# Attention kernel: the value products of two steps issued together at every second step, with a third probability buffer

**Profile.** The page is one execution under the profiler, slowest core; times in us unless marked ns, Lnnn a source line. Parts: engine busy times, 40 slices in busy tenths (PEclk is TensorE's granted clock), DMA queues, the critical chain, the costliest instruction groups (busy, mean ns, idle before and its releaser), DMA issues. The chain is left out here.

```text
span 1691.1 us, 24341 instructions
## 1 busy us (share of the span) xinstructions
PE 1487.7 (88%) x9384; PEld 1039.8 (61%) x9384; DVE 712.2 (42%) x1251; ACT 557.5 (33%) x818; POOL 218.0 (13%) x212
## 2 busy tenths in 40 slices
PE   2499999999969993799999999999366999999998
PEld 2378878788758882344444444444154888887886
DVE  6511112121244444678787787876044111111111
ACT  3621121212133331056566665666411111112120
POOL 5521120202000001000000000000121211102020
PEclk8589999999979996589999999999688999999999
DMA  5140102020146564816364453550373311010201
GB/s 168 60 159 26 50 6 68 0 74 0 50 143 175 152 179 111 93 29 95 59 99 75 76 102 59 97 78 31 102 221 135 143 34 42 13 62 6 68 0 62
DMA packets 108714, 135.20 MB, mean 80 GB/s; under 512 B 30288, under 2 KB 66848, under 8 KB 108000
## 3 DMA queue, kind: packets, MB, share of 16 engines
q1 hardware_dynamic: 99520, 101.65, 25.8%
q0 software_dynamic: 4704, 24.13, 5.1%
q10 hardware_dynamic: 4416, 8.39, 1.6%
HBM read 85.51 MB, written 48.10 MB: 79 GB/s over the span
## 5 line engine op out<-in xcount | busy, mean ns | idle before, releaser
L1076 ACT ACTIVATE a_probs<-a_pst 128x1024 f32<-128x1024 f32 (+3 forms) x384 | 296.3, 814 | 234.3 <-PE a_pst L1101 188.8
L1029 DVE TENSOR_REDUCE a_max_half<-a_psc 128x1 f32<-128x512 f32 (+2 forms) x448 | 266.3, 646 | 63.2 <-PE a_psc L1130 32.8
L1130 PE MATMUL a_psc<-a_ks,a_qs 48*128 48x512 f32 (+3 forms) x768 | 213.2, 418 | 58.4 <-DMA a_qs<-ql_scratch 38.0
L442 DVE TENSOR_TENSOR f_g<-f_sa,f_pb 128x512 f32<-128x512 f32 (+1 forms) x88 | 60.5, 687 | 430.1 <-ACT f_sa L483 430.1
L505 POOL TENSOR_TENSOR f_gl<-f_g,f_gh 128x512 fp32r<-128x512 f32 (+1 forms) x88 | 113.4, 1289 | 573.6 <-ACT f_gh L485 573.6
L483 ACT ACTIVATE f_sa<-f_pa 128x512 f32<-128x512 f32 (+1 forms) x88 | 52.6, 598 | 378.3 <-PE f_pb L526 378.3
L1152 PE MATMUL a_pst<-a_qs,a_ks 50*128 50x512 f32 (+3 forms) x768 | 163.1, 422 | 7.7 <-ACT a_probs L1076 6.7
L1130 PEld LDWEIGHTS a_psc<-a_ks,a_qs 48*128 48x128 f32 x768 | 100.8, 196 | 109.8 <-DVE a_max_half L1029 50.0
L1180 PE MATMUL a_po<-a_probs,a_vq 128*17 128x512 f32 (+3 forms) x1536 | 163.0, 496 | 0.0
L1152 PEld LDWEIGHTS a_pst<-a_qs,a_ks 50*128 50x128 f32 x768 | 73.2, 187 | 139.9 <-ACT a_probs L1076 110.9
L526 PE MATMUL f_pa<-f_xnh,w1h 128*128 128x512 f32 (+1 forms) x352 | 140.2, 398 | 2.8 <-DVE f_xnl L426 2.8
(11 more groups left out here) (158 smaller groups left out, 2275.1 us busy)
## 6 DMA issues: line engine op xcount, KB each, us to landing
a_ks<-kh_scratch SPq DMA_DIRECT2D x64, 128.0 KB, 6.9
a_qs<-qh_scratch SPq DMA_DIRECT2D x128, 64.0 KB, 6.0
o_scratch<-a_osb POOLq DMA_DIRECT2D x32, 256.0 KB, 4.7
f_res<-in_x SPq DMA_DIRECT2D x20, 256.0 KB, 2.7
f_res<-x_scratch SPq DMA_DIRECT2D x20, 256.0 KB, 2.6
f_xr<-in_x SPq DMA_DIRECT2D x18, 256.0 KB, 2.8
qxr<-x_scratch SPq DMA_DIRECT2D x18, 256.0 KB, 4.6
f_xr<-x_scratch SPq DMA_DIRECT2D x18, 256.0 KB, 2.7
```

What stands on the lines that cost most here:

```text
L442: nc.vector.tensor_tensor(g32[ht % 2][0:n, :], sa[ht % 2][0:n, :], pb[ht % 2][0:n, :], ALU.mult).then_inc(g_ok, 1)
L1029: nc.vector.tensor_reduce(to, scores, AX.X, ALU.max).then_inc(mx_ok, 1)
L1076: nc.scalar.activation(pr[g % 2][:, 2 * pair:2 * pair + 2, 0:width], pst[pair][:, :, 0:width], ACT.Exp, scale=SCALE).then_inc(ex_ok, 1)
L1130: last[x] = nc.tensor.matmul(outs[x][:, n, :], qs[q % RINGQ][at, i // HQ, p, i % HQ * P:(i % HQ + 1) * P], ks[q % RINGQ][at, p, half * HAL ...
```

**Timings so far.**

| | us |
|---|---|
| time, median of 3 runs (lowest to highest) | 1687.44 (1684.52 to 1729.62) |
| time of the profiled execution | 1692.79 |
| its span in the profile | 1691.1 |
| PE busy | 1487.7 (88%) |
| DVE busy | 712.2 (42%) |
| ACT busy | 557.5 (33%) |

**Reference program.**

```python
x = x + 0.5 * ffn(layernorm(x), w1, s1, w2, s2, w3, s3)   # 4-bit weights, hidden size 1376
x = x + attention(layernorm(x), wq, wk, wv, wo)           # 32 heads of 16 channels, rotary positions
x = x + 0.5 * ffn(layernorm(x), w1, s1, w2, s2, w3, s3)

def attention(x, wq, wk, wv, wo):
    ...
    scores = jnp.einsum('bqhd,bkhd->bhqk', xq, xk) * scale
    scores = jnp.where(causal[None, None], scores, NEG_INF)
    probs = jax.nn.softmax(scores.astype(jnp.float32), axis=-1)
    out = jnp.einsum('bhqk,bkhd->bqhd', probs, xv).reshape(B, T, C)
    return out @ wo.T
```

**Change tried.** A third probability buffer is added and the buffer of a step goes by its number modulo 3. At even steps no value product is issued; at odd steps those of the step before and of the step itself are issued one after the other. All matmuls, exponentials and maxima are the same in number and size.

```diff
-        pr = [sb(f"probs{i}", [P, 4, HALF], F32) for i in range(2)]
+        pr = [sb(f"probs{i}", [P, 4, HALF], F32) for i in range(3)]
...
-                        nc.scalar.activation(pr[g % 2][:, 2 * pair:2 * pair + 2, 0:width],
+                        nc.scalar.activation(pr[g % 3][:, 2 * pair:2 * pair + 2, 0:width],
                                              pst[pair][:, :, 0:width], ACT.Exp, scale=SCALE).then_inc(ex_ok, 1)
...
                         last = nc.tensor.matmul(po[32 * h:32 * h + ONES, q0 - half * HALF:HALF],
-                                                vq[q % 2][:, j, h, :], pr[g % 2][:, h, 0:width],
+                                                vq[q % 2][:, j, h, :], pr[g % 3][:, h, 0:width],
...
                         done = units(done, upto(g) if pair == 1 else (done + upto(g) + 1) // 2)
-                    values(g)
+                    if g % 2 == 1:
+                        values(g - 1)
+                        values(g)
```

**Forecast.** The prediction took PE to bound the stage, its order hanging together by short waits. 48 x 0.35 us lost less 96 x 0.12 us saved gave +5 us and a little more: 1694 us, range 1671 to 1716 us.

**Effect.** Change in run time: +8.4%.

| | before | changed |
|---|---|---|
| median of 4 runs, us (lowest to highest) | 1692.9 (1684.52 to 1729.62) | 1834.49 (1818.06 to 1840.08) |
| ratio to before, 95% interval | | 1.0838 (1.0732 to 1.0944) |
| span of the profiled execution, us | 1691.1 | 1829.7 |

A ratio leaves out the runs that took over 1.5% more than the fastest run of the same kernel.

A forecast was written before the change was run, and what follows sets the result against it.

The forecast's parts named there:

- PE bounds the stage: In the attention stage, PE is busy 95 of 100 us at the full granted clock, DVE 80 and ACT 63.
- short waits for DVE and ACT: In the step shown, the last unit waits for DVE until 920.54 and the value products start at 920.98.
- The saving of 0.12 us for each pair of steps: One switch between scores and values saved per two steps, about 0.12 us; over 96 pairs at most some 12 us.
- The working given for it: Values hold PE 0.98 us; two passes of 512 columns at 2.4 GHz are 0.85 us, the switch about 0.12 us.
- The added wait: Last of eight units in two steps waits for the fifth's reduction; values start at 4.27 us, not 3.92: 0.35 lost.
- A wide pair with eight units: About half of the double steps, 48 in the sum: each loses 0.35 us, less 0.12 us saved.
- Pairs with six or seven units: The double steps with fewer than eight units: should lose nothing and keep the 0.12 us saved.
- the terms: 48 x 0.35 less 96 x 0.12, or +5 us, a little more where ACT's output copy precedes an awaited exponential.
- that the clock stays: In the attention stage: no term of its own; the prediction only read PE there as at the full granted clock.

**Why the prediction was wrong.**

The prediction was 1694 us (1671 to 1716), no change to speak of; measured were 1834.49 us, 8.4% slower.

**The main cause is TensorE's clock.** The attention stage took 620 us in place of 478, at a mean granted clock of 0.71 in place of 0.99: about 360 us at 1.2 GHz where there had been 10. PE's idle time in the stage was 24 us after and 26 before, so it is the same work done slower, not more waiting. When matmuls were added to the changed kernel (each score matmul of the second pass issued twice), its clock stayed at 0.98 and it took 1742.03 us, 92 us less, with more work. The order before with the same extra matmuls took 1737.58 us. So once the clock is held, the two orders differ by less than 0.3%.

**That PE bounds the stage was right**, and also that its order hangs together by short waits for DVE and ACT. The prediction used those waits only as time lost. They also make the stretch between two groups of values thin in matmul work. With each maximum over half of the columns, which took 133 us of DVE's work out of the stage, the changed order held a clock of 0.97 and took 1661.5 us; the old order with the same halved maxima took 1661.35 us.

**The saving of 0.12 us for each pair of steps was right in size.** Two wide sets of values took 1.84 us together where one took 0.98. The working given for it was not: two passes of 512 columns at 2.4 GHz are 0.43 us by one column a cycle, not 0.85. It is the trace that bears out the 0.85, as a second set lengthened the first by 0.86 us.

**The added wait was sized wrongly, and put on the wrong pairs.** A wide pair with eight units was to lose 0.35 us less 0.12, or 0.23 us; at the full clock it took 6.01 us where the same two steps had taken 5.99, so it lost 0.02. Pairs with six or seven units were to gain 0.12 us; the one with six units and the transposing of maxima took 5.53 us against 5.28 and lost 0.25. Together the terms were to give +5 us. The two kernels with doubled scores differ by 4.5 us, within their intervals, but with terms off in both directions that nearness is luck.

**The step that failed is one that had no term in the sum: that the clock stays.** The prediction read PE as "busy 95 of 100 us there, at the full granted clock". It took that clock over for the changed order, and all durations with it; the clock cost some 140 us there, against a sum of +5. In the old order values stand in every step. In the changed one PE went from 904.70 to 908.77 us without any, idled 0.41 us of the 2 us from 906 to 908, and the clock fell at about 908.3. Two sets of values, of 512 and 384 columns, then took 3.11 us in place of 1.70. The first 38 of the 41 falls in the stage came behind such a stretch: in the 3 us before, at most 0.10 us of value products and 0.3 to 0.4 us of idling. The Trainium skill, "TensorE: Matmul & The Clock Gate", section "A second HAM failure mode: psum-queue depth-cycling", tells of a kernel in which PE's brief idling between groups of matmuls was frequent enough for the clock to swing between its two levels. The trace agrees: the waits here are short, 0.31 us the one at 906.4, and the clock swings all through the stage. Short waits alone do not tell the two orders apart, though: the kernel before idled 26 us in its stage, and its clock fell once.

**The rivals.** The third buffer alone, with the values where they had been, took 1696.95 us (ratio 0.9976, 0.9933 to 1.0019): no part of the loss. Value products are not the only thing that holds the clock, as the doubled scores did it too. Nor is a long stretch without them enough: with the doubled scores such a stretch of 4.7 us, little of it idle, left the clock up. What stays open is how the loss divides between grouping and delay. With the values a step late in every step, never two sets together and the output copied later, the kernel took 1805.25 us (from 1740.57 to 1869.89) at a clock of 0.74 in the stage. There the clock was low until 926 us and then fell 4 times, where with the pairs it rose at 731 us and fell 41 times. So pairs are not the only order that loses it, and the delay, which is a part of the pairs, may have a share in their loss. How thin a stretch may be before the clock falls was not settled.

**What to carry to other kernels.**

Before moving matmul work to another place in PE's order, look at what it leaves behind: dense matmuls that stand between groups with waits may be what holds the clock. A forecast from durations read at one clock is good only if the new order keeps that clock; so give the fall of the clock a price and a chance of its own. In 100 us at 1.2 GHz, with the values a step late, PE got through 640 matmuls, against 1004 in 100 us of the kernel before, so a stage wholly at 1.2 GHz would have cost some 0.6 of its 478 us again, an estimate. If a small reorder costs far more than its waits could, read the granted clock by stage before anything else, and add matmuls or take waits away to test it.

**What the runs showed that was not expected.**

- The clock fell while PE was busy 1.59 of 2 us, with no wait longer than 0.31 us in the stretch shown. In the old order it held with PE busy 1.63 of 2 us, value products being 1.02 us of that.
- Being busy did not bring the clock back. With the values a step late and the output copied later, PE was busy 99.93 us of 100 (its ends are modelled) at a clock of 0.50, and the clock did not rise before 926 us, 195 us into the stage. The Trainium skill, "TensorE: Matmul & The Clock Gate", section "Part 1: The HAM clock gate (the "warmup" mystery)", says that the default state is throttled and that activity releases it. By that rule alone the clock would have risen here; it did not, so a PE that is busy by the profile is not enough.
- More work made a kernel faster: 768 matmuls added to the changed kernel took it from 1834.49 to 1742.03 us.
